# Eight transposed-chunk buffers, a shifted schedule of chunks and softmax, and two of four last-entry tiles on GpSimd

## The edit

x_T gets eight buffers instead of four, so that a chunk waits for the product of the group two before it. The chunks of the next entry go two per slot into slots 0 to 6, the groups into slots 1, 3, 5 and 7, fold into slot 7 (and the softmax with it, one slot earlier), the transposes of p and r into slot 14, and chunk 19 into slot 15. In the last entry GpSimd adds the tiles t = 0 and t = 2, and the oscale tiles alternate between two PSUM banks, so that the product of a slot waits for the copy of two slots before.

```diff
-    XTB = 4
-    assert CQ * CT == P and BW <= CT and XTB == CQ
+    XTB = 8
+    assert CQ * CT == P and BW <= CT and XTB == 2 * CQ
...
-        FIRST = {1: 5, 2: 7, 3: 8, 4: 10, 5: 11, 6: 12, 7: 14, 11: 16, 12: 17, 13: 18, 14: 19}
-        SECOND = {0: 4, 1: 6, 3: 9, 6: 13, 7: 15}
+        FIRST = {1: 5, 2: 7, 3: 9, 4: 11, 5: 13, 6: 15, 11: 16, 12: 17, 13: 18, 15: 19}
+        SECOND = {0: 4, 1: 6, 2: 8, 3: 10, 4: 12, 5: 14}
...
-        GROUP = {1: 0, 3: 1, 6: 2, 8: 3}
-        FOLD = 8
+        GROUP = {1: 0, 3: 1, 5: 2, 7: 3}
+        FOLD = 7
         TAKE = FOLD + 1
-        PTR = UN - 1
+        PTR = UN - 2
...
-        POOL_T = 2
+        POOL_TS = (0, 2)
...
-            return sum(i % T != POOL_T for i in range(s + 1))
+            return sum(i % T not in POOL_TS for i in range(s + 1))
+
+        def pool_tiles(s):
+            return s + 1 - dve_tiles(s)
+
+        def os_bank(ahead, s):
+
+            return psM[:] if not ahead and s % 2 else psOs[:]
...
                     for q in range(Q):
-                        s = T * q + POOL_T
-                        pool.wait_ge(mul_done, k.at(UN, s + OSB + 1))
-                        xs = xb[:, k.par, POOL_T, q * QW:(q + 1) * QW]
-                        nc.gpsimd.tensor_tensor(xs, xs, scaled[:, s % OSB], ALU.add).then_inc(pool_out_ok, 1)
+                        for t in POOL_TS:
+                            s = T * q + t
+                            pool.wait_ge(mul_done, k.at(UN, s + OSB + 1))
+                            xs = xb[:, k.par, t, q * QW:(q + 1) * QW]
+                            nc.gpsimd.tensor_tensor(xs, xs, scaled[:, s % OSB], ALU.add).then_inc(pool_out_ok, 1)
...
-                        evac_x(u, k.at(C, C + u + 1), k.at(Q, Q + u // CQ))
+                        evac_x(u, k.at(C, C + u + 1), k.at(Q, Q + u // CQ - 1))
...
-                    if not ahead and s >= OSB and t == POOL_T:
-                        act.wait_ge(pool_out_ok, q)
+                    if not ahead and s >= OSB and t in POOL_TS:
+                        act.wait_ge(pool_out_ok, pool_tiles(s - OSB))
...
-                    to = by if not ahead and t == POOL_T else pre
+                    to = by if not ahead and t in POOL_TS else pre
...
-                           xT[:, jj].rearrange("p t n -> p (t n)"), start=(grp == 0), stop=(grp == Q - 1))
+                           xT[:, (grp * CQ + jj) % XTB].rearrange("p t n -> p (t n)"), start=(grp == 0), stop=(grp == Q - 1))
...
-                        pe.wait_ge(oscale_ok, k.at(UN, s + 1))
-                        mm(psOs[:], rT[:, k.par, t, :], oparts[:, sl], start=True, stop=True).then_inc(os_done, 1)
+                        pe.wait_ge(oscale_ok, k.at(UN, s + 1 if ahead or s < 2 else s))
+                        mm(os_bank(ahead, s), rT[:, k.par, t, :], oparts[:, sl], start=True, stop=True).then_inc(os_done, 1)
```

More of the change, by code:

```diff
@@ L329, in last_block @@
                         sp.wait_ge(out_ok, k.at(UN, OSB + dve_tiles(T * q + t)))
-                        if t >= POOL_T:
-                            sp.wait_ge(pool_out_ok, q + 1)
+                        sp.wait_ge(pool_out_ok, pool_tiles(T * q + t))
                     if q == Q - 1:
@@ L536, in _ @@
                 for u in EVAC.get(w, []):
-                    evac_x(u, u + 1, u // CQ if u >= XTB else None)
+                    evac_x(u, u + 1, u // CQ - 1 if u >= XTB else None)
                 if w in SPLIT:
@@ L587, in body @@
                     act.wait_ge(os_done, k.at(UN, s + 1))
-                    if not ahead and s >= OSB and t == POOL_T:
-                        act.wait_ge(pool_out_ok, q)
+                    if not ahead and s >= OSB and t in POOL_TS:
+                        act.wait_ge(pool_out_ok, pool_tiles(s - OSB))
                     else:
                         act.wait_ge(mul_done, k.at(UN, s + 1))
-                    nc.scalar.activation(scaled[:, s % OSB, :], psOs[:], ACT.Copy).then_inc(oscale_ok, 1)
+                    nc.scalar.activation(scaled[:, s % OSB, :], os_bank(ahead, s), ACT.Copy).then_inc(oscale_ok, 1)
                     u = unit(SECOND, s, ahead, ahead2)
                     if u is not None:
-                        evac_x(u, k.at(C, C + u + 1), k.at(Q, Q + u // CQ))
+                        evac_x(u, k.at(C, C + u + 1), k.at(Q, Q + u // CQ - 1))
                     if ahead2 and s - 1 in GSLOT:
@@ L788, in add_tile @@
                     q, t = divmod(s, T)
-                    if not ahead and t == POOL_T:
+                    if not ahead and t in POOL_TS:
                         return
@@ L960, in wait_pre @@
                         pe.wait_ge(out_ok, k.at(UN, OSB + u + 1))
-                    elif u % T == POOL_T:
+                    elif u % T in POOL_TS:
                         pe.wait_ge(mul_done, k.at(UN, OSB + u + 1))
```

## What the kernel has to compute

```python
def cond(x, A, B, ids):                       # x (8, 512, 2048), rank 16, 8 adapters
    Bx = jnp.einsum('bni,bri->bnr', x, B[ids])
    return jnp.einsum('bnr,bor->bno', Bx, A[ids])
def ffn(x, weight, bias, gate_w, ics, ocs):
    xf = x.reshape(-1, H)
    routing = softmax(xf @ gate_w.T, axis=1)  # 8 experts
    out = xf * (routing @ ics) @ sign(weight).T * (routing @ ocs) + bias
    return out.reshape(B, S, -1)
result = x + ffn(cond(x, A, B, ids), weight, bias, gate_w, ics, ocs)
```

## Baseline

| | before |
|---|---|
| median of the timed runs | 411.31 us |
| profiled execution, own time | 411.48 us |
| its span | 409.7 us |
| TensorE busy | 375.7 us (92%) |
| VectorE busy | 215.1 us (53%) |
| ScalarE busy | 210.6 us (51%) |
| GpSimd busy | 244.4 us (60%) |
| TensorE busy from 70 to 353 us | 276.83 of 283 us |
| TensorE busy from 353 to 385 us (entry 6) | 29.93 of 32 us |
| TensorE busy from 385 to 410 us (entry 7) | 18.20 of 25 us |
| VectorE busy from 385 to 410 us | 20.14 us |
| multiply, add on VectorE | 696 ns, 690 ns each |
| add on GpSimd in the last entry | 1,269 ns each |
| copy of a chunk, of an oscale tile on ScalarE | 597 ns, 596 ns each |
| load of a quarter of x (1 MB), median from issue to landing | 5.1 us |
| store of a quarter (1 MB), median from issue to landing | 4.3 us |

### One profiled run, no edit

One profiled execution on the slowest core, in us unless ns is written; L12 is line 12 of the kernel. 1 busy time (PEld: TensorE's weight loads), 2 busy tenths in 40 slices (PEclk: granted clock), 3 DMA queues, 4 the chain that ended last, 5 costly groups with the idle time before them and its releaser, 6 DMA issues.

```text
span 409.7 us, 6138 instructions
## 1 busy us (share of the span) xinstructions
PE 375.7 (92%) x1982; PEld 198.7 (49%) x1982; DVE 215.1 (53%) x412; ACT 210.6 (51%) x354; POOL 244.4 (60%) x237
## 2 busy tenths in 40 slices
PE   0759989999999999999999999999999999998894
PEld 0645645655554545454545454555554555554331
DVE  5652332256953345365943245465933245366995
ACT  1567976465844334465834344456734344465552
POOL 3351205999789433199899241399899151499022
PEclk9979999999999999999999999999999999999998
DMA  7999995907765353267566253276566445262366
GB/s 238 416 410 411 411 421 158 354 2 258 256 207 207 102 206 107 99 239 276 206 207 218 102 193 142 100 252 225 209 206 208 161 146 187 103 226 103 136 241 239
DMA packets 40957, 87.98 MB, mean 215 GB/s; under 512 B 4698, under 2 KB 5850, under 8 KB 38618
## 3 DMA queue, kind: packets, MB, share of 16 engines
q1 hardware_dynamic: 40922, 87.53, 58.5%
HBM read 53.67 MB, written 33.55 MB: 213 GB/s over the span
## 4 chain that ended last, share of the span: by engine, by line
PE 71%; DMA 9%; POOL 7%; ACT 6%; issue 3%; SPq 1%; DVE 1%; ACTq 1%; POOLq 0%; DVEq 0%
PE ps_m L849 22%; PE ps_pre L998 20%; PE ps_x_T L826 11%; DMA x_rows<-in_L_ffn_weight_dram 9%; PE ps_p_T L835 7%; POOL x_rows L436 6%; PE ps_oscale L996 6%; PE ps_pre L849 2%; ACT scaled L535 2%; ACT scaled L592 2%; PE ps_p_T L843 1%; ACT m_rows L512 1%; PE ps_p_T L858 1%; ACT x_T L509 1%; SPq L311 0%
## 5 line engine op out<-in xcount | busy, mean ns | idle before, releaser
L436 POOL TENSOR_TENSOR x_rows<-x_rows,bias_rows 128x512 f32<-128x512 f32 x128 | 158.0, 1273 | 14.0 <-DMA bias_rows<-in_L_ffn_bias_dram 14.0
L803 DVE TENSOR_TENSOR ps_pre<-ps_pre,scaled 128x512 f32<-128x512 f32 x124 | 86.3, 696 | 141.8 <-ACT scaled L592 113.2
L509 ACT ACTIVATE x_T<-ps_x_T 128x512 f32<-128x512 f32 x128 | 73.9, 597 | 112.4 <-PE ps_x_T L826 98.9
L998 PE MATMUL ps_pre<-m_rows,p_T 128*128 128x512 f32 x256 | 131.3, 593 | 0.3 <-DVE x_rows L794 0.3
L849 PE MATMUL ps_m<-sign_w_T,g_parts 128*128 128x512 fp8e4 x448 | 104.6, 381 | 0.0
L592 ACT ACTIVATE scaled<-ps_oscale 128x512 f32<-128x512 f32 x128 | 76.3, 596 | 25.3 <-PE ps_oscale L996 25.1
L826 PEld LDWEIGHTS ps_x_T<-ident,x_rows 128*128 128x128 f32 x512 | 61.3, 142 | 55.6 <-issue 47.6
L794 DVE TENSOR_TENSOR x_rows<-ps_pre,x_rows 128x512 f32<-128x512 f32 x124 | 85.6, 690 | 3.3
L462 POOL TENSOR_TENSOR g_parts<-g_full,g_parts 128x512 f16<-128x512 f32 x24 | 27.9, 1161 | 88.3 <-ACT g_parts L503 88.3
L826 PE MATMUL ps_x_T<-ident,x_rows 128*128 128x128 f32 x512 | 76.0, 277 | 0.0
L849 PEld LDWEIGHTS ps_m<-sign_w_T,g_parts 128*128 128x128 f16 x448 | 43.7, 98 | 55.6 <-issue 13.3
(11 more groups left out here) (109 smaller groups left out, 166.1 us busy)
## 6 DMA issues: line engine op xcount, KB each, us to landing
x_rows<-in_x_dram SPq DMA_DIRECT2D x32, 1024.0 KB, 5.1
out_dram<-x_rows SPq DMA_DIRECT2D x31, 1024.0 KB, 4.3
x_rows<-in_L_ffn_weight_dram SPq DMA_DIRECT2D x16, 1024.0 KB, 11.0
a_cols<-in_L_cond_A_dram SPq DMA_DIRECT2D x1, 1024.0 KB, 6.1
m_rows<-in_L_cond_B_dram SPq DMA_DIRECT2D x1, 1024.0 KB, 9.0
bias_rows<-in_L_ffn_bias_dram SPq DMA_DIRECT2D x1, 1024.0 KB, 10.5
out_dram<-x_rows SPq DMA_DIRECT2D x4, 256.0 KB, 3.2
out_scale_stack<-p_T SPq DMA_DIRECT2D x9, 32.0 KB
```

The lines of the kernel that those rows point to most:

```text
L436: nc.gpsimd.tensor_tensor(xs, xs, biasb[:, q * QW:(q + 1) * QW], ALU.add).then_inc(xbias_ok, 1)
L509: nc.scalar.activation(xT[:, u % XTB], psT[:, u % 2, :].rearrange("p (t n) -> p t n", t=T), ACT.Copy).then_inc(xT_ok, 1)
L803: V.tensor_tensor(to, pre, by, ALU.mult).then_inc(mul_done, 1)
L998: mm(psPre[:, bank(k, s)], pT[:, k.par, t, :], m[:, sl], start=True, stop=True).then_inc(pre_done, 1)
```

## Forecast, written ahead of the run

TensorE was taken to bound the kernel from 70 us on, so only its waits and the last entry could give time. -2.5 - 1.2 - 1.5 + 1.8 = -3.4 us gave 407.9 us, range 406.2 to 410.0.

## Measured

New time over old: 0.9976, so close to no change.

The changed kernel takes 410.46 us, median of 20 runs (409.22 to 413.33), the kernel before 411.37 us, median of 20 runs (411.05 to 412.26): ratio 0.9976, 95% interval 0.9967 to 0.9985. It is faster by 0.9 us, a quarter of a per cent, where 3.4 us were forecast. The profiled execution took 410.45 us.

The account below looks back on a forecast made before the run.

Parts of the forecast that it names:

- last entry: In the last entry, TensorE's step replaces VectorE's pace (1.1 us) and VectorE's softmax backlog melts (0.4 us): -1.5 us.
- late loads of x: Chunk 12 starts earlier, near its load's landing; 0.6 us charged in each of three entries whose load waits for a store: +1.8 us.
- chunks two per slot, groups earlier: In four entries without new m products, x product waits for the last copied chunk, 2.7 us, are removed: -2.5 us.
- turn of the entry: Chunk 19, some 0.4 us of work in three entries, fills the oscale wait behind p's and r's copies: -1.2 us.
- waits for the last copied chunk: Group 3 directly followed chunk 15 in four entries; chunk 15 one slot earlier removes 2.7 us of waits, taken as 2.5 us.
- about balanced with TensorE there: VectorE gets softmax work in slots now free of transposes, about balanced with TensorE; no time was charged.
- case given for slower: Loads 1.5 us later than the median in three entries, VectorE holding up slots 7 to 10 by 0.7 us in four: 412.6 us.

## Looking back

### Why the prediction had the direction but not the size

The kernel became faster by 0.9 us instead of the 3.4 us forecast, because two costs of the new schedule took 4.6 of the 5.5 us that the rest of the change brings. One is late loads of x: with loads cut to a quarter of their rows the changed kernel took 407.88 us instead of 410.46 us (2.6 us), while the same cut left the kernel before at 411.34 us. The other is the fold and softmax moved one slot earlier, with the transposes of p and r and chunk 19: with these put back the changed kernel took 407.82 us, and with the short loads as well 405.84 us, 2.0 us below the short loads alone. (The runs with short loads leave out three of four row tiles of x for entries 2 to 7.)

Term by term, in us against the kernel before. Short entries are 0, 2, 4 and 6, which make no new m; long ones are 1, 3 and 5.

| term | forecast | measured | read from |
|---|---|---|---|
| last entry | -1.5 | -1.4 | only the last entry changed: 409.93, kernel before 411.33 |
| chunks two per slot, groups earlier | -2.5 | -4.1 | changed kernel with the softmax put back and short loads: 405.84, kernel before 411.29; less the last entry |
| turn of the entry, with softmax and p's transposes one slot earlier | -1.2 | +2.0 | changed kernel with short loads 407.88; with the softmax put back as well 405.84 |
| late loads of x | +1.8 | +2.6 | changed kernel 410.46; with short loads 407.88 |
| sum | -3.4 | -0.9 | 410.46, kernel before 411.37 |

The sum closes because each row starts where another ends. Taken in the other order, the softmax's place costs 2.6 us (410.46 to 407.82 us) and the loads 2.0 us (407.82 to 405.84 us).

- **The last entry was right.** The prediction said that VectorE's 4.60 us for four tiles would give way to TensorE's 4.32 us. Measured were 4.31 us for four tiles; GpSimd, with two adds of 1.27 us in four slots, was idle 0.60 to 0.89 us before each after its first.

- **The waits for the last copied chunk were right in mechanism and too small in size.** In each short entry group 3 waited for the copy of chunk 15, 0.69 us by the trace; all four waits went, and counted from start to start each had cost 0.84 us, 3.4 us in sum. Not foreseen: in slot 4 of the three long entries the group and the second chunk now fill a wait for ScalarE, which copies a quarter of m there before the oscale tile (before, this slot took 1.92 us there and 1.51 us in a short entry: 0.40 us each, 1.2 us). Together 4.6 us; the runs gave 4.1 us, the traces 4.3 us (304.38 less 300.11 us for entries 0 to 6). Where the remaining tenths went was not shown.

- **The turn of the entry (from its last slots into the next entry) is the step that failed.** The prediction booked 1.2 us for chunk 19, to be done in the wait behind the copies of p and r, and put the price of the moved fold and softmax at nothing, having looked for it on VectorE alone ("about balanced with TensorE there"). The price was on ScalarE, and TensorE paid it, some 3.0 us by the traces. In slot 8 of a long entry ScalarE copies m (0.69 us) and then oscale (0.59 us); the fold, 0.81 us on TensorE, used to stand between slot 8's products and the next oscale product and covered this. With the fold in slot 7 TensorE pauses 0.57 us, and with short loads the long entries take 58.94 us, where they take 58.36 us with the fold put back. In the short entries 0, 2 and 4 the wait for the oscale copy behind the softmax's exponential grew from 0.25 to 0.69 us: chunk 16 in slot 11 had covered part of it, and the softmax moved away from chunk 16. The gain that was booked came in part: the wait at the turn shrank from 0.83 to 0.30 us in these three entries, but some 0.28 us came up one slot later. Net 0.2 us lost for each of them. The sizes of the three parts are read from the traces; they were put back only together.

- **The late loads were seen, but in another place and too small.** The prediction charged 0.6 us for chunk 12 in the three short entries whose load waits for a store. In the trace chunk 12 pauses 0.56 us in entry 6 and under 0.1 us in the two others, while chunk 8 pauses 0.51 and 1.11 us in the long entries 1 and 3. The short entry ahead of each stores and loads 4 MB each way in 32 us, and its loads are still being issued when the long entry begins. The prediction moved the chunk earlier by its place in the slots, but took the issue time of the load from the trace before, as though it were fixed: the load that chunk 8 of entry 3 needs went out 1.85 us later (206.15 instead of 204.30), because it stands behind a store that ran beside another load. That store was issued at the same time as before (199.66 and 199.72) and held the load back for 6.5 us instead of 4.6 us. The load beside it had slipped first, from 195.02 to 198.15 us: it stands behind the store of entry 2's second quarter, which went out 1.2 us later (191.84 for 190.64), as slot 7's products, which complete that quarter, start 1.3 us later (188.93 for 187.60) now that the chunks stand ahead of them.

  The Trainium skill says in "DMA: Bandwidth & Descriptors", section "Issuing engines are not separate DMA queues", that transfers end up on the same 16 DMA engines and interleave there; the trace agrees, for a load and a store that SyncE issued: from 200.5 to 204.9 us, with both under way, the two together moved some 400 GB/s, 358 to 440 in each slice of 0.2 us, where one load by itself had moved some 400 GB/s too, from 189 to 191 us.

- **The direction was in part luck.** Had the chunks given the 2.5 us that were booked, the other terms as measured would have made the kernel 0.7 us slower. The gain that was booked too small made up for part of the two costs.

- **The range was too narrow.** Its upper end, 410.0 us, left 2.1 us for all errors together, and the turn alone was 3.2 us off. The case given for slower does not add up either: loads 1.5 us later in three entries and 0.7 us in four are 7.3 us, which on 407.9 us make 415.2 us (413.4 us if they stand in place of the 1.8 us charged) and not 412.6 us. The changed kernel also scatters, 409.22 to 413.33 us in 20 runs; it did so less with short loads (407.69 to 408.01 us in 4 runs), but also with the softmax put back and full loads (407.39 to 408.29 us in 5 runs), so the late loads do not explain the scatter alone.

What stays open: why the store of entry 2's second quarter held the next load back for 6.3 us where the kernel before took 4.4 us (191.84 to 198.15 and 190.64 to 195.02). No load ran beside it; the trace shows it moving 338 to 399 GB/s until 195.4 us and then some 20 to 30 GB/s until 197.6 us. Open too is what TensorE waits for in the 0.28 us at the start of the entries after a short one, and in 0.35 us more at the start of entry 3, which the trace puts down to nothing that it shows and which is gone with short loads. Neither was tried.

### What to carry to other kernels

Moving work earlier on the engine that bounds the kernel moves its due dates: for every transfer that it needs, compare the new due time with the load's issue plus landing, and let the issue move too, where it hangs on a store that hangs on the same schedule. A piece of work may also be covering another engine's copy, as the fold of 0.81 us did here; before moving it, look at what the next instruction behind it would wait for in its old place. The Trainium skill advises, in "DMA: Bandwidth & Descriptors", section "Rules for kernel authors", to issue a transfer early and to wait late; the kernel before, whose chunk 8 began 11 us after its load's issue (215.44 against 204.30), had that room and lost nothing to loads, and the change spent it: chunk 8 was due 5.6 us after the issue (211.8 against 206.15) and started after 6.7 us.

### What the runs showed of the hardware

Without late loads the schedule repeats closely: the three long entries took 58.36 us each and the short entries 0, 2 and 4 took 31.33 us each in the run with the softmax put back and short loads. Cutting the loads of x to a quarter, while the stores stayed, changed the kernel before by less than its measurement shows (411.34 against 411.29 us): three quarters of these loads, beside the engines' work, cost nothing there, where no product waits for a load. In the changed kernel, where three products wait for one, they cost 2.6 us.
